# Expert rows in 512-byte pieces, and a block transpose with a stride of four elements, for all sixteen experts

## What was changed

All experts now load their rows as the first one did: each partition takes whole 512 B pieces of a row, where it took 128 B pieces (32 elements), so that a DMA has 256 pieces in place of 1,024. The block transpose then picks every fourth element. With it the contraction is numbered another way, so the key weights are read as `(p c)` and not as `(c p)`: a partition takes four neighbouring rows, still in pieces of 1,024 B.

```diff
-    wkey_v = A["w_key"].rearrange("e (c p) f -> e p c f", p=P)
-
-    wkey_first = A["w_key"][0].rearrange("(p c) f -> p c f", p=P)
+
+    wkey_v = A["w_key"].rearrange("e (p c) f -> e p c f", p=P)
@@
             def load_unit(e, u):
-                if u < KU and isinstance(e, int) and e == 0:
-                    src = wkey_first[:, :, u * CAP:(u + 1) * CAP]
-                    dst = w_raw[:, u, :].rearrange("p (c f) -> p c f", c=DC)
-                elif u < KU:
+                if u < KU:
                     src = wkey_v[bass.ds(e, 1), :, :, u * CAP:(u + 1) * CAP].rearrange("a p c f -> (a p) c f")
@@
             def load_rows(e):
 
-                rows = xk_dram[bass.ds(e * CAP, CAP), :].rearrange("(k s) (c a i) -> a k (s c) i", k=32, a=4, i=32)
-                for a in range(4):
-                    sp.dma_start(xrow[32 * a:32 * a + 32, :].rearrange("k (b i) -> k b i", i=32), rows[a]
-                                 ).then_inc(ld_xrow, 16)
-
-            def load_first_rows():
-                rows = xk_dram[0:CAP, :].rearrange("(k s) (a m) -> a k s m", k=32, a=4)
+                rows = xk_dram[bass.ds(e * CAP, CAP), :].rearrange("(k s) (a m) -> a k s m", k=32, a=4)
                 for a in range(4):
                     sp.dma_start(xrow[32 * a:32 * a + 32, :].rearrange("k (s m) -> k s m", m=P), rows[a]
                                  ).then_inc(ld_xrow, 16)
@@
-            load_first_rows()
+            load_rows(0)
@@
             def row_blocks(e):
                 dve.wait_ge(ld_xrow, 64 * (e + 1))
                 dve.wait_ge(t_lo, e)
-                nc.vector.transpose(row_t[:], xrow[:]).then_inc(r_blocks, 1)
-
-            def first_row_blocks():
-                dve.wait_ge(ld_xrow, 64)
                 nc.vector.transpose(row_t[:].rearrange("p (s c k) -> p s c k", c=DC, k=32),
                                     xrow[:].rearrange("p (s i c) -> p s c i", c=DC, i=32)).then_inc(r_blocks, 1)
@@
-            first_row_blocks()
+            row_blocks(0)
```

## The computation

```python
x = x + cond_attention(cond, x)                      # (4, 1024, 512)
xk, xr = x + dxprev * time_maa_k, x + dxprev * time_maa_r
e_idx = token_ids.reshape(N) * HASH_PRIME % E        # E = 16
slot = where(pos < C, e_idx * C + pos, E * C)        # C = 256 rows for each expert
expert_in = zeros(E * C + 1, D).at[slot].set(xk)[:E * C].reshape(E, C, D)    # D = 512
h = square(relu(einsum('ecd,edf->ecf', expert_in, w_key)))                   # F = 1024
expert_out = einsum('ecf,efd->ecd', h, w_value)
y = concat(expert_out, 0)[slot]
out = x + sigmoid(xr @ w_recept.T) * y
```

## Baseline

| | before |
|---|---|
| median of 3 runs | 1032.17 us (1030.9 to 1032.56) |
| the profiled execution: its own time, its span | 1034.49 us, 1032.7 us |
| busy, share of the span: PE, DVE, ACT, POOL | 98%, 68%, 59%, 48% |
| DMA engines busy, 780 to 880 us | 1.00, 263 GB/s |
| `xrow<-xk_slots` DMAs | 64, 128 KB each, 6.0 us to landing |
| `w_raw<-in_L_cond_w_key` DMAs | 64, 512 KB each, 7.4 us to landing |
| idle before `h_lo` on POOL, until ACT | 192.6 us |
| `relu` L714 on ACT waiting for VectorE, 680 us to the end | 12.4 us in 13 waits |

### Profiler output for the unedited kernel

One profiled execution on the slowest core, in us unless ns is written; L12 is line 12 of the kernel. 1 busy time (PEld: TensorE's weight loads), 2 busy tenths in 40 slices (PEclk: granted clock), 3 DMA queues, 4 the chain that ended last, 5 costly groups with the idle time before them and its releaser, 6 DMA issues.

```text
span 1032.7 us, 14581 instructions
## 1 busy us (share of the span) xinstructions
PE 1012.3 (98%) x4716; PEld 838.5 (81%) x4716; DVE 702.3 (68%) x961; ACT 608.4 (59%) x1084; POOL 499.0 (48%) x422
## 2 busy tenths in 40 slices
PE   8999999999999999999999999999999999999997
PEld 6788887888887888887888888778888888888885
DVE  4786478578577578577568576867766777676773
ACT  3336563356463355453345456477888878888874
POOL 0073346455356364366383678623444534444534
PEclk9999999999999999999999999999999999999999
DMA  6630021312251302252301134689999999999983
GB/s 219 230 84 0 22 72 62 123 38 76 64 192 62 132 29 64 72 194 72 123 31 51 62 127 159 214 266 233 272 243 252 285 253 266 275 237 283 258 231 41
DMA packets 181785, 154.12 MB, mean 149 GB/s; under 512 B 94936, under 2 KB 145624, under 8 KB 180456
## 3 DMA queue, kind: packets, MB, share of 16 engines
q1 hardware_dynamic: 171336, 126.19, 41.6%
q0 software_dynamic: 10400, 27.31, 10.4%
HBM read 112.27 MB, written 41.21 MB: 149 GB/s over the span
## 4 chain that ended last, share of the span: by engine, by line
PE 82%; DVE 4%; ACT 2%; issue 2%; DMA 0%; SPq 0%; POOL 0%; POOLq 0%; ACTq 0%; DVEq 0%
PE ps L1339 22%; PE ps L1341 22%; PE ps L1340 22%; PE ps L1555 10%; PE ps L1561 5%; DVE xr_part L947 1%; DVE xT_lo L761 1%; ACT wu_hi L557 1%; DVE pT_lo L761 1%; DMA xrow<-xk_slots 0%; ACT relu L714 0%; DVE xr_part L944 0%; ACT hsq L720 0%; SPq L481 0%; ACT relu L710 0%
## 5 line engine op out<-in xcount | busy, mean ns | idle before, releaser
L1300 POOL TENSOR_TENSOR h_lo<-hsq,h_hi 128x512 fp32r<-128x512 f32 x64 | 83.1, 1299 | 192.6 <-ACT hsq L720 192.6
L1555 PE MATMUL ps<-xe,wu_hi 128*128 128x512 f32 x512 | 173.7, 397 | 1.5 <-DVE wu_lo L761 1.2
L761 DVE TENSOR_TENSOR wu_lo<-w_raw,wu_hi 128x1024 fp32r<-128x1024 f32 x128 | 152.4, 1221 | 12.7 <-ACT wu_hi L557 12.7
L599 ACT ACTIVATE ps<-prob_t 32x256 f32<-32x256 f32 x356 | 134.8, 379 | 22.3 <-DVE prob_t L997 18.0
L557 ACT ACTIVATE wu_hi<-w_raw 128x1024 fp32r<-128x1024 f32 x128 | 130.2, 1051 | 0.0
L1561 PE MATMUL ps<-xe,wu_lo 128*128 128x256 f32 x512 | 123.0, 281 | 0.0
L633 ACT ACTIVATE prob<-ps,neg_max 128x1024 f32<-128x1024 f32 x32 | 35.7, 1117 | 139.0 <-DVE neg_max L990 139.0
L1561 PEld LDWEIGHTS ps<-xe,wu_lo 128*128 128x128 f32 x512 | 96.8, 189 | 10.6
L1555 PEld LDWEIGHTS ps<-xe,wu_hi 128*128 128x128 f32 x512 | 88.8, 188 | 15.0 <-DVE wu_lo L761 1.7
L1339 PE MATMUL ps<-wu_hi,h_hi 128*128 128x512 f32 x256 | 100.3, 392 | 0.5
L1339 PE MATMUL ps<-v_hi,pT_hi 128*128 128x512 f32 x256 | 100.1, 391 | 0.0
(11 more groups left out here) (196 smaller groups left out, 2350.6 us busy)
## 6 DMA issues: line engine op xcount, KB each, us to landing
w_raw<-in_L_cond_w_key SPq DMA_DIRECT2D x64, 512.0 KB, 7.4
w_raw<-in_L_cond_w_value SPq DMA_DIRECT2D x64, 512.0 KB, 5.8
g_row<-gate_slots SPq DMA_DIRECT2D x16, 514.0 KB, 5.4
x<-in_x SPq DMA_DIRECT2D x4, 2048.0 KB, 9.7
out<-x SPq DMA_DIRECT2D x4, 2048.0 KB, 8.1
xrow<-xk_slots SPq DMA_DIRECT2D x64, 128.0 KB, 6.0
gate_rows<-xr SPq DMA_DIRECT2D x25, 256.0 KB, 2.0
xr<-gate_rows SPq DMA_DIRECT2D x100, 64.0 KB, 2.0
```

Source lines behind the costliest of these rows:

```text
L599: op = nc.scalar.activation(out, in_, ACT.Copy)
L761: tt(out, in_, hi_part.bitcast(F32), ALU.subtract).then_inc(done, 1)
L1300: tt(h_lo[:, 2 * g:2 * g + 2, :].rearrange("p f n -> p (f n)"), hsq[:, g % 2, :], h_hi[:, 2 * g:2 * g + 2, :].rearrange("p f n -> p (f n)" ...
L1555: return nc.tensor.matmul(both, wu_hi[:, g, at:at + P], xe[:, c, :, :].rearrange("p k n -> p (k n)"), start=start, stop=stop)
```

## On the chip

Slower: a run takes 0.91% more time than it did.

| | before | after |
|---|---|---|
| median of 4 runs | 1031.54 us (1030.53 to 1032.56) | 1040.76 us (1039.81 to 1042.01) |
| profiled execution: its own time, its span | 1034.49 us, 1032.7 us | 1040.63 us, 1038.9 us |
| DVE busy | 702.3 us | 714.0 us |

The kernel became slower: the ratio is 1.0091, with a 95% interval of 1.0078 to 1.0105, or 9.2 us on the medians.

A forecast was written before the change was run, and what follows sets the result against it. TensorE's loop (22.13 us) bounded the kernel before; after, the ACT and VectorE loop (about 22.80 us) would. Sum: 1032.2 + 11.0 - 1.2 - 2.0 = 1040 us, range 1035.5 to 1043.5.

The forecast's parts named there:

- The two loops: Through the experts: TensorE's period 22.13 us, the ACT and VectorE loop's 22.01; the longer transpose makes the latter about 22.80, so TensorE waits.
- The sum for the experts: Fourteen block transposes, for experts 2 to 15, lie in the ACT and VectorE loop: 14 x 0.79 = 11.0 us more.
- lead that the loop had won: By the last expert's start, the ACT and VectorE loop's lead absorbs about 1.2 us, estimated from 0.12 us per expert.
- The loads bring little: Smaller DMA work for rows and key weights gains little: later transposes do not wait for rows, nothing waits for key weights.
- the gain at the start: Second expert's transpose loses its 2.78 us wait for rows; the chain behind moves ahead by 2.78 - 0.79, about 2.0 us.
- strongest way to the other side: Longer transpose fits into ACT's existing waits (L714 0.72 us, L710 2.81 us); TensorE keeps its pace, about 1030 us.

## Review

### Why the prediction held, and where one term missed

The main cause of the 9.2 us: the block transpose that reads every fourth element takes 2042 ns in place of 1237, and it stands in a loop between ACT and VectorE that had 0.12 us of slack per expert against TensorE. Two runs show it. With that transpose alone put into the kernel before, the time rose from 1030.99 to 1042.34 us. With the whole change, but the transpose moved out of the stretch that closes the loop, it was 1030.89 us.

- **The two loops.** The prediction read two periods from ACT's waits, 22.13 us for TensorE and 22.01 us for the loop (first relu of an expert, row split, weight splits, transpose, output products, first sum), and said that the loop would become 22.80 us and TensorE would have to wait. Measured after the change: 22.81 us for the loop, and TensorE's first hidden groups 22.82 us apart on the mean of fourteen experts (319.51 / 14). With the new transpose alone, in the kernel before, the period was 22.81 us and the time 1042.34 us, against 1030.99 us for the kernel before on that chip.
- **The sum for the experts.** Forecast: 14 x 0.79 = 11.0 us, less 1.2 us of lead that the loop had won by the last expert, so 9.8. Measured: 14 x 0.805 = 11.3 us, of which 10.1 us came through (9.65 us from TensorE's first group of expert 1, the second expert, to that of expert 15, and 0.48 us more up to VectorE's first sum there); the lead took up about 1.1 us. The forecast 1.2 us came near this, but 0.12 us per expert over fourteen experts is 1.7 us, and the prediction does not show what brought it to 1.2. On TensorE's first groups alone the 1.7 us fit: 11.3 - 1.7 = 9.6, against 9.65. The 0.48 us came back at expert 15, where ACT had not waited for VectorE's first sum before the change and waited 0.38 us after it.
- **The loads bring little.** This held: with the new loads and the old transpose the kernel took 1029.73 us, a ratio of 0.9991 (0.998 to 1.0002). Its trace is 1.30 us ahead at the second expert, all of it from rows that land sooner.
- **The term that missed is the gain at the start.** The prediction let all of the 2.78 us vanish that the second expert's transpose had waited for its rows, and so took 2.0 us off for the start. Only 0.4 us came off. The transpose began 1.2 us sooner (7.37 us after the first transpose was done, not 8.57) and was 0.8 us longer. SP issued the four loads in 3.21 us where it took 5.18, but the rows were there only 4.16 us after the last issue (668.76 - 664.60), where that had been 3.39 us (673.43 - 670.04). So the issue was 1.97 us shorter and the landing behind it 0.77 us longer, and 1.58 us of the wait stayed. The step that failed is taking the whole wait as the gain: 1.2 of its 2.78 us went, and the longer transpose used up 0.8 of these. In two other runs with the new loads that transpose began 7.27 and 7.71 us after the first one, 1.3 and 0.9 us sooner than before. Why the landing takes longer the runs do not settle.
- **Why the total was close.** 1040 us forecast, 1040.76 measured. Per part the forecast was 9.8 - 2.0 = 7.8 us, added to the earlier median of 1032.17; the two traces show 10.13 - 0.39 - 0.07 = 9.67 us, the medians 9.2 us, and the median of before came out at 1031.54 in all its runs. The missed gain and the lower base partly cancel, so it is partly luck that the total comes within 0.8 us.
- **The prediction's strongest way to the other side** was that the longer transpose fits into waits that ACT has anyway. It did not, because the work on VectorE between the row split and the first sum has no idle time (8.94 us, from 868.50 to 877.44 in one expert). It does when the transpose is moved behind the first sum: the whole change then took 1030.89 us, a ratio of 0.9997 (0.9988 to 1.0007), with VectorE busy 714.5 us as before the move (714.0).

Why the read is slower is not settled by these runs. The same 128 x 1024 elements cost 0.79 ns more for each element of a partition (805 ns / 1024). The Trainium skill (SBUF — State Buffer, section "Door 1: The DMA port swizzle") says that SBUF is read in lines of 16 bytes, and that an access which crosses to a new line pays a penalty. A stride of four fp32 elements is 16 bytes, so every read would do that, and the longer transpose, 2042 ns in place of 1237, agrees with it. The same note counts four fp32 elements as a stride that is free, and this the 2042 ns do not bear out. The stride was not tried apart from the pattern with more dimensions that comes with it.

### What to carry to other kernels

When one engine reads 98% busy, look for a second loop with nearly the same period: take the distance between two starts of the same instruction in successive rounds, once for an instruction released by the busy engine and once for one released by the others. An operation that stands in a chain without idle time costs its full growth once that loop's slack (here 0.12 us a round) is used up; the same operation moved to where its engine waits can cost nothing. And when a change speeds up one part of a DMA, do not count the whole wait for it as won: of 2.78 us, 1.2 went here.

### What the runs showed of the hardware that had not been expected

A quarter of the pieces did not clearly make the row loads land sooner, though it shortened their issue. Tile xrow before and then after, of its DMA instructions and of the landing:

```profile
L481 SPq DMA_DIRECT2D xrow<-xk_slots x60: 561/2445/4049, 664.9 to 970.4; - x60
...
DMA to landing us min/median/max: 3.5/6.0/9.5
```

```profile
L477 SPq DMA_DIRECT2D xrow<-xk_slots x64: 561/642/1913, 653.0 to 971.8; - x64
...
DMA to landing us min/median/max: 3.4/7.4/9.0
```

SP's issue of one load fell from a median of 2445 ns to 642 ns, while the shortest issue is 561 ns with either. The landing went from 6.0 to 7.4 us, beside weight loads that keep the DMA engines 0.96 to 0.98 busy in this stretch. The size of the pieces does not explain that step: with the new pieces and the old transpose the median was 7.4 us too, but with the new pieces and the transpose moved it was 5.5, and with the old pieces and the new transpose 5.8. The queue's page line after, against 171,336 packets and 41.6% before:

```profile
q1 hardware_dynamic: 125256, 126.19, 41.2%
```

The packets fell by 46,080 = 60 x 768, with nearly the same share of engine time for the same 126.19 MB. The Trainium skill (DMA: Bandwidth & Descriptors, section "Specifications") gives 512 B as the smallest transfer for full line rate. The trace does not show a gain from it here: from 128 B to 512 B the share moved by 0.4 points, more than half of it by the longer span, and with the new loads and the old transpose the share was 41.9% and the time did not change by more than its noise.
